# A decoder layer's second stage: four subtractions leave GpSimd, scatters and counts change

## The chip, the cores and the metric

One core of a Trainium2 chip runs the whole kernel in one launch. The metric is the device time of an execution in microseconds, as the median of several runs. A profile of one execution gives the start and the length of each instruction; its span runs from the first instruction to the last. The engines are TensorE (PE; its weight loads are PEld), VectorE (DVE), ScalarE (ACT), GpSimd (POOL) and SyncE (SP), which issues most transfers.

## The reference

Sixteen sequences of 128 tokens with 256 features pass through one decoder layer: self-attention (a linear and a windowed branch with a gate), cross-attention over a context, and a mixture of 32 experts, of which each token takes four, beside a shared expert. Each part is followed by a layer norm. Cut to what the second stage computes:

```
q, k, v = x @ Wq.T, ctx @ Wk.T, ctx @ Wv.T          # 16 heads of 16
attn = softmax(q k^T / 4)                            # 128 x 128 per head
x = layernorm(x + (attn v) @ Wo.T)
scores = sigmoid(x @ router.T)                       # 32 experts, 4 groups of 8
pick the 2 best groups, then the 4 best experts; weights = 2.5 * scores / their sum
x = layernorm(x + sum_k weight_k * expert_k(x) + shared_expert(x))
```

## The kernel before

The kernel has three stages. The first is self-attention. The second, which the change is about, does the cross-attention, the routing, the placing of each token's row in a table in DRAM that is sorted by expert (`x_rows`), and the shared expert; it also brings the experts' weights into SBUF. The third runs the experts on tiles of that table. A tile is one sequence, n = 0 to 15.

Products of float32 values are made of 16-bit ones: a value is split into a high part (its 16-bit copy, made by ScalarE) and a low part (the value less the high part, a subtraction on GpSimd or VectorE), and three products are added.

In the second stage every engine has a loop over i, and each loop calls the steps of several tiles with a lag: `scores(i - 3)` works on tile i - 3, `pow_(i - 5)` on tile i - 5, the scatters on tile i - 9. An engine runs its list strictly in order; semaphores hold a step until its data or its buffer is ready. An iteration here is one i. The lists are written by hand, and the order of uses of each PSUM bank is in `ORDERS`; `wait_turn` holds a use until the one before it in its bank has been read. Routing is done on pairs of tiles: an odd i runs scores_, groups, picks and chosen, an even i (from 8 on) runs counts, weights, places, slots_ and payload.

What one iteration does, for the steps that matter here:

- TensorE: scores, weighted (the value products), x2_T (flip of tile i - 6), q_proj, logits, k_proj, ao_T (flip of the attention output), heads_back, counts, x1_T (flip of the input), v_proj, mins_T, out_proj, scores_T. logits needs ScalarE's copy of the flipped x2 tile (tile hT, line 1495). Once i reaches 17, the shared expert follows.
- ScalarE: x1_high, we_high(i-4, 0) (three pieces of expert weights, line 1433), oT_, x2T_ (tile hT), xq_high, logits_exp, xk_high, aT_, x1T_, xv_, minT_, ao_high, c_high, four exps, xhl_high, we_high(i-6, 1) (two pieces).
- VectorE: four mins, min_parts, weights, xq_low, xk_low, places, rsx_ and ao_, scores_, st (the statistics of the layer norm, lines 1595 and 1598), groups, x2 (needs pow_), slots_, payload, picks, chosen.
- GpSimd: x1_low, a scatter, we_low(i-4, 0), a scatter, c_low, ao_low, pow_ (1 / sqrt of the variance, lines 1376 and 1378), xhl_low, a scatter, we_low(i-6, 1), a scatter. A scatter is an indirect transfer of 128 rows (line 1392).
- SyncE: the context of a tile, the expert weights in two loads per tile (line 1323), and `spread_rows`, which copies a tile's rows four times for the scatters (line 1330).

The staging tile of the expert weights has one buffer per half k. Its load waits until the low parts of the tile before it are done:

```
def expert(n, k):
    if live(n):
        wait(sp, we_lo_done[k], len(PIECES[k]) * n)
        sp.dma_start(east[:, k], experts[:, n, k]).then_inc(we_in[k], 16)
...
for i in range(NB + 7):
    context(i + 1)
    expert(i - 2, 0)
    spread_rows(i - 7)
    expert(i - 4, 1)
```

## Time and profile before

| | |
|---|---|
| Time, median of 3 runs | 777.93 us (776.02 to 780.96) |
| The profiled execution | 777.59 us |
| Its span | 775.8 us |
| Busy in the span | PE 605.5 us (78%), VectorE 511.9 (66%), ScalarE 490.0 (63%), GpSimd 517.2 (67%) |
| Second stage | from about 272 us to about 558 us of the span |
| Mean granted TensorE clock | 0.916 |

Busy is the time in which an engine ran an instruction; waiting on a semaphore isn't in it. The granted clock is 1.0 at TensorE's upper level and 0.5 at its lower one.

### The profile page before, as it was taken

The page shows a single profiled execution, that of the slowest core. Times are in us where ns is not written, and L with a number is a line of the kernel's source. Part 1 is how long each engine was busy: PE and PEld are TensorE (multiplying, and loading weights), DVE is VectorE, ACT ScalarE, POOL GpSimd, SP SyncE. Part 2 cuts the span into 40 slices and gives each one's busy share as a digit, 9 for nine tenths or more (in the row PEclk, how much of TensorE's full clock was granted, in tenths as well). Part 3 has the DMA queues.
Part 4 walks back from the last instruction along what each step waited for, and adds up shares of the span by engine and source line. Part 5 has one row for each costly group of instructions (what it writes and reads, how often), then busy time and mean ns, then how long its engine had stood idle before and what let it go on. Part 6 is the DMA issues. An engine that isn't in the chain of part 4 may idle for free.

```text
span 775.8 us, 24821 instructions
## 1 busy us (share of the span) xinstructions
PE 605.5 (78%) x8356; PEld 508.8 (66%) x8356; DVE 511.9 (66%) x2022; ACT 490.0 (63%) x1336; POOL 517.2 (67%) x667
## 2 busy tenths in 40 slices
PE   2899999999997567788787767864688777777384
PEld 1678989888886556676666656653677666666262
DVE  3988999988884235688878875671555555454364
ACT  3899999998996346877666676430455555455122
POOL 4758999999898624657877886683055555555574
PEclk9999999999998769998978998776999999999787
DMA  9310000001000022153453544356744354442194
GB/s 290 108 28 3 3 2 3 3 15 50 3 3 2 1 63 76 51 149 114 145 157 111 158 139 131 109 180 169 200 128 113 103 158 143 141 134 77 45 345 164
DMA packets 53643, 77.84 MB, mean 100 GB/s; under 512 B 8456, under 2 KB 42512, under 8 KB 52880
## 3 DMA queue, kind: packets, MB, share of 16 engines
q1 hardware_dynamic: 42768, 56.50, 24.9%
q0 software_dynamic: 7632, 16.87, 6.1%
q10 hardware_dynamic: 3120, 2.88, 1.1%
q8 instruction: 70, 1.15, 0.6%
q14 instruction: 53, 0.43, 0.2%
HBM read 48.62 MB, written 27.49 MB: 98 GB/s over the span
## 4 chain that ended last, share of the span: by engine, by line
PE 25%; POOL 13%; issue 10%; DVE 7%; ACT 5%; another core or an unknown queue 2%; DMA 1%; ACTq 0%; DVEq 0%; POOLq 0%; SPq 0%
PE bank L2298 6%; POOL x_rows L1392 4%; PE bank L1759 4%; PE bank L2269 3%; POOL we_lo L1363 3%; PE bank L2287 2%; PE bank L1908 2%; PE bank L2238 1%; PE bank L2279 1%; DVE eh L2200 1%; ACT we_hi L1433 1%; ACT pT L1465 1%; PE bank L1848 1%; POOL ya L2088 1%
## 5 line engine op out<-in xcount | busy, mean ns | idle before, releaser
L2080 POOL DMA_INDIRECT y_rows<-front,ix x95 | 93.5, 984 | 106.0 <-DVE ix L2184 82.2
L565 ACT ACTIVATE sc<-sc,mn 128x128 f32<-128x128 f32 x256 | 82.6, 416 | 2.5 <-DVE mn L781 2.5
L2105 ACT ACTIVATE gT<-bank 128x512 f16<-128x512 f16 x95 | 56.4, 595 | 27.9 <-DVE eh_lo L2188 11.6
L1392 POOL DMA_INDIRECT x_rows<-rows,slot_ix x64 | 64.3, 1005 | 14.3 <-issue 14.3
L1363 POOL TENSOR_TENSOR we_lo<-east,we_hi 128x256 f16<-128x256 f32 (+1 forms) x80 | 59.6, 772 | 0.7
L781 DVE CUSTOM_DVE_ANT_0 sc<-bank,rel 128x128 f32<-128x128 f32 x256 | 57.6, 286 | 0.8 <-issue 0.5
L2180 DVE COPY front<-bank 128x256 f32<-128x256 f32 x63 | 26.4, 419 | 42.3 <-PE bank L2298 37.0
L1552 DVE TENSOR_REDUCE mnx<-bank 128x4 f32<-128x512 f32 x64 | 39.6, 720 | 14.4 <-PE bank L1807 14.4
L790 DVE TENSOR_TENSOR pT_lo<-bank,pT_hi 128x512 f16<-128x512 f32 x64 | 43.1, 675 | 5.2 <-ACT pT_hi L572 5.0
L965 PE MATMUL bank<-hT,w_hi 128*128 128x128 f16 x384 | 41.9, 222 | 1.2 <-POOL hT L375 0.9
L1465 ACT ACTIVATE pT<-bank 128x512 f32<-128x512 f32 x64 | 33.3, 600 | 14.7 <-PE bank L1833 14.6
L572 ACT ACTIVATE pT_hi<-bank 128x512 f16<-128x512 f32 x64 | 38.5, 603 | 4.5 <-PE bank L924 4.2
L924 PE MATMUL bank<-ident,sc 128*128 128x128 f32 x256 | 39.4, 277 | 1.1 <-DVE k_lo L771 1.1
L2269 PE MATMUL bank<-we_hi,gT 128*128 x252 | 37.9, 273 | 2.9 <-issue 2.0
L2114 ACT ACTIVATE eh_hi<-bank 128x128 f16<-128x128 f32 x63 | 17.3, 274 | 36.1 <-PE bank L2298 28.8
L2287 PE MATMUL bank<-ident,hT 128*128 128x128 f16 x380 | 37.0, 219 | 1.4 <-DVE front L2178 0.7
L2279 PE MATMUL bank<-ident,eh 128*128 128x128 f32 x63 | 17.9, 284 | 25.9 <-DVE eh L2200 25.3
L1807 PE MATMUL bank<-front 32*128 32x256 f16 x384 | 15.5, 298 | 27.7 <-ACT pT L1465 22.4
L1908 PE MATMUL bank<-hT,w_hi 128*128 128x128 f16 x256 | 27.2, 235 | 8.8 <-issue 6.7
L1759 PE MATMUL bank<-w_hi,front 128*128 128x256 f16 x120 | 26.1, 319 | 9.9 <-DVE front L1706 9.9
L1352 POOL TENSOR_TENSOR front<-front 128x256 f16<-128x256 f32 x14 | 9.4, 669 | 36.4 <-ACT front L1416 36.4
L2178 DVE TENSOR_SCALAR front<-bank,hT 128x256 f32<-128x256 f32 x32 | 15.3, 479 | 25.7 <-remote 13.9
(316 smaller groups left out, 2439.9 us busy)
## 6 DMA issues: line engine op xcount, KB each, us to landing
east<-in_experts SPq DMA_DIRECT2D x32, 384.0 KB, 3.5
hT<-x_rows SPq DMA_DIRECT2D x95, 129.0 KB
rows<-xhl SPq DMA_DIRECT2D x16, 512.0 KB
hT<-y_rows SPq DMA_DIRECT2D x16, 512.0 KB, 5.5
x_rows<-pad_block SPq DMA_DIRECT2D x32, 129.0 KB, 2.5
wst<-in_wcat SPq DMA_DIRECT2D x8, 256.0 KB, 7.1
front<-in_ctx_t SPq DMA_DIRECT2D x16, 128.0 KB
out<-fin ACTq DMA_DIRECT2D x16, 128.0 KB, 4.6
```

Of the source, the lines that this page charges most:

```text
L565: done = act.activation(sc[:, g, j], sc[:, g, j], ACT.Exp, bias=mn[:, n % 2, g, j:j + 1], scale=-1.0)
L781: dve.tensor_tensor_reduce(out=sc[:, g, j], in0=sc_bank[g][:, j * P:(j + 1) * P], in1=rel[:, g, j], scale=-1.0, scalar=-NEG, op0=ALU.add, ...
L790: dve.tensor_tensor(pT_lo[:, g % 2], pT_bank[g][:].rearrange("p (h k) -> p h k", h=GH), pT_hi[:, g % 2], ALU.subtract).then_inc(pT_rd[g], 1)
L1363: pool.tensor_tensor(pair(shared.we_lo, piece, n), arrived(piece), pair(shared.we_hi, piece, n), ALU.subtract).then_inc(we_lo_done[k], 1)
L1392: pool.indirect_dma_start(shared.x_rows, bass.IndirectOffsetOnAxis(ap=slot_ix[:, n, k:k + 1], axis=0), rows4[:, q, k], None).then_inc(shar ...
L1759: last = pe.matmul(room[u][:, m * width:(m + 1) * width], lhs(x_, k, m), rhs(y_, k, m), start=first and t == 0, stop=t == 5)
L1908: done = pe.matmul(gate_up(b, j)[:, m], W[x_][:, k, col + m * P:col + (m + 1) * P], shared.xT[:, 2 * n + b, y_, k], start=t == 0, stop=t == 5)
L2080: pool.indirect_dma_start(c.y_rows, bass.IndirectOffsetOnAxis(ap=ix[:, n % IX], axis=0), yo[:, n % YO], None, bounds_check=NDEST - 1, oob_ ...
L2105: act.activation(gT[:, n % U], GT_BANK[n % len(GT_BANK)], ACT.Copy).then_inc(gt_r, 1)
L2269: done = pe.matmul(GU_BANK[n % len(GU_BANK)][:, 0:2 * EI].rearrange("p (m w) -> p m w", m=2), gT[:, n % U, x_, k], E[y_][k][:, :, bass.ds( ...
L2287: done = pe.transpose(GT_BANK[n % len(GT_BANK)][:, part, k], xg.bitcast(F16)[:, n % G, (part * KT + k) * P:(part * KT + k + 1) * P], c.ide ...
L2298: done = pe.matmul(DN_BANK[n % 2][:, 0:D].rearrange("p (h w) -> p h w", h=2), H[x_][:, n % U], E[y_][KT][:, :, bass.ds(e, EI)], start=t == ...
```

## The change

The input x and the attention output are flipped as float32 by TensorE (two transposes each instead of four of 16 bits); ScalarE copies the high part out of PSUM and VectorE subtracts the low part out of PSUM. So x1_high, x1_low, ao_high and ao_low go, and x1T_high, x1T_low, aT_high and aT_low come. The low parts of the context (c_low) and of the weight pieces 3 and 4 (we_low of the second half) move from GpSimd to VectorE. GpSimd's list is put in another order, its four scatters stand together at the head of an iteration, and they wait for the value products of tile n + 5. The mask of chosen experts and the two matrices that count it become 16-bit. XT2 leaves the bank of TX and XT for the bank of S1 and T1, and CN goes to the bank of S0 and T0. Two copies (tri16, ones16) are made by ScalarE at the end of the first stage. On VectorE xq_low, aT_low and xk_low stand ahead of weights; on TensorE ao_T stands ahead of k_proj, and x1_T ahead of counts.

```
-        ORDERS = [["S0", "LG", "T0"],
-                  ["S1", "CN", "T1"],
+        ORDERS = [["S0", "LG", "CN", "T0"],
+                  ["S1", "XT2", "T1"],
...
-                  ["TX", "XT2", "XT", "GU0"],
+                  ["TX", "XT", "GU0"],
...
-        selc = s2("selc", [P, 2, NE])
+        selc = s2("selc", [P, 2, NE], F16)
...
+        FREE_LAG = 5
...
 GpSimd
-                def we_low(n, k):
+                def we_low(n):
                     if live(n):
+                        k = 0
                         for j, piece in enumerate(PIECES[k]):
...
                         if k == 0:
+                            pool.wait_ge(xpv_ps, 2 * min(n + FREE_LAG + 1, NB))
                             pool.wait_ge(spread[q], 16 * (n // RR + 1))
...
                 for i in range(NB + 10):
-                    x1_low(i)
-                    scatter(i - 10, 2)
-                    we_low(i - 4, 0)
-                    scatter(i - 10, 3)
-                    c_low(i - 1)
-                    ao_low(i - 4)
+                    scatter(i - 9, 0)
+                    scatter(i - 9, 1)
+                    scatter(i - 9, 2)
+                    scatter(i - 9, 3)
                     pow_(i - 5)
+                    we_low(i - 4)
                     xhl_low(i - 5)
-                    scatter(i - 9, 0)
-                    we_low(i - 6, 1)
-                    scatter(i - 9, 1)
...
 ScalarE
+                def x1T_high(n):
                     if FRONT_X <= n < NB:
                         act.wait_ge(filled["XT"], n + 1)
                         wait(act, filled["XPQ"], n - 1)
-                        act.activation(x1T[:, n % 2], flipped("XT"), ACT.Copy).then_inc(emptied["XT"], 1)
+                        act.activation(x1T[:, n % 2, 0], features("XT"), ACT.Copy).then_inc(x1hi_r, 1)
...
+                def aT_high(n):
                     if live(n):
                         act.wait_ge(filled["XT2"], n + 1)
                         wait(act, filled["XWO"], n - 1)
-                        act.activation(aT[:, n % 2], flipped("XT2"), ACT.Copy).then_inc(emptied["XT2"], 1)
+                        act.activation(aT[:, n % 2, 0], features("XT2"), ACT.Copy).then_inc(aThi_r, 1)
...
                 for i in range(NB + 11):
-                    x1_high(i)
                     sh_high(i - FIRST_SH - 1)
                     we_high(i - 4, 0)
                     oT_(i - 4)
                     x2T_(i - 6)
                     xq_high(i - 2)
                     logits_exp(i - 6)
+                    aT_high(i - 5)
                     xk_high(i - 2)
-                    aT_(i - 5)
-                    x1T_(i)
+                    x1T_high(i)
                     xv_(i - 3)
                     minT_(i - 3)
-                    ao_high(i - 4)
                     c_high(i - 1)
...
 VectorE
+                def x1T_low(n):
+                    if FRONT_X <= n < NB:
+                        dve.wait_ge(x1hi_r, n + 1)
+                        dve.tensor_tensor(x1T[:, n % 2, 1], features("XT"), x1T[:, n % 2, 0], ALU.subtract).then_inc(emptied["XT"], 1)
+
+                def aT_low(n):
+                    if live(n):
+                        dve.wait_ge(aThi_r, n + 1)
+                        dve.tensor_tensor(aT[:, n % 2, 1], features("XT2"), aT[:, n % 2, 0], ALU.subtract).then_inc(emptied["XT2"], 1)
+
+                def c_low(n):
+                    if FRONT <= n < NB:
+                        dve.wait_ge(chi_r, n + 1)
...
+                        dve.tensor_tensor(c_lo[:, n % 2], cst[:, n % 2], c_hi[:, n % 2], ALU.subtract).then_inc(clo_r, 1)
+
+                def we_low(n):
+                    if live(n):
+                        k = 1
+                        for j, piece in enumerate(PIECES[k]):
+                            dve.wait_ge(we_hi_done[k], len(PIECES[k]) * n + j + 1)
+                            dve.tensor_tensor(pair(shared.we_lo, piece, n), arrived(piece), pair(shared.we_hi, piece, n), ALU.subtract
+                                              ).then_inc(we_lo_done[k], 1)
...
                     min_parts(i - 3)
+                    xq_low(i - 2)
+                    aT_low(i - 5)
+                    xk_low(i - 2)
                     weights(i - 7)
-                    xq_low(i - 2)
-                    xk_low(i - 2)
+                    x1T_low(i)
                     places(i - 7)
...
                     groups(i - 6)
+                    c_low(i - 1)
                     x2(i - 5)
...
                     chosen(i - 6)
+                    we_low(i - 6)
                     sh_add(i - FIRST_SH - 1)
...
 TensorE
-                        pe.wait_ge(x1lo_r, n + 1)
-                        flip("XT", x1[:, n % 2])
+                        for k in range(KT):
+                            last = pe.transpose(features("XT")[:, k], xs[:, n, k * P:(k + 1) * P], ident[:])
+                        last.then_inc(filled["XT"], 1)
...
-                        for at, parts in ((0, ((shared.tri, 0),)), (NE, ((shared.tri, 1), (shared.ones, 0))), (2 * NE, ((shared.ones, 0), (shared.ones, 1)))):
+                        for at, parts in ((0, ((shared.tri16, 0),)), (NE, ((shared.tri16, 1), (shared.ones16, 0))), (2 * NE, ((shared.ones16, 0), (shared.ones16, 1)))):
...
                     logits(i - 6)
+                    ao_T(i - 5)
                     k_proj(i - 2)
-                    ao_T(i - 5)
                     heads_back(i - 4)
+                    x1_T(i)
                     counts(i - 7)
-                    x1_T(i)
                     v_proj(i - 3)
```

## Rows read from the trace of the kernel before

**Rows 1.** Page, busy time and costliest groups: GpSimd and its scatters.

```profile
PE 605.5 (78%) x8356; PEld 508.8 (66%) x8356; DVE 511.9 (66%) x2022; ACT 490.0 (63%) x1336; POOL 517.2 (67%) x667
...
L1392 POOL DMA_INDIRECT x_rows<-rows,slot_ix x64 | 64.3, 1005 | 14.3 <-issue 14.3
```

**Rows 2.** Windows, iterations 6, 13 and 14: stretch, length, busy time per engine.

```profile
304.30:315.20 10.90, 8.39 (x181) 6.96 (x181) 5.79 (x14) 8.09 (x22) 5.22 (x9) 1.00 0.13 38
...
406.40:421.80 15.40, 11.06 (x191) 9.17 (x191) 12.21 (x44) 9.40 (x24) 11.20 (x15) 0.89 0.47 147
421.80:434.70 12.90, 10.00 (x184) 8.42 (x186) 10.17 (x32) 8.95 (x23) 11.21 (x15) 0.87 0.47 140
```

**Rows 3.** Timeline, hT in iteration 6; logits waiting for it in 18: start, length.

```profile
306.67 0.59 ACT L1495 ACTIVATE hT<-bank 128x512 f16<-128x512 f16 x1
...
467.10 0.20 PE L1886 MATMUL bank<-w_hi,hT 128*128 128x32 f16 x2 [2.63 <-ACT hT L1495]
```

**Rows 4.** Timeline of GpSimd, iteration 13.

```profile
413.78 1.91 POOL L1363 TENSOR_TENSOR we_lo<-east,we_hi 128x256 f16<-128x256 f32 x3
...
418.49 0.66 POOL L1352 TENSOR_TENSOR front<-front 128x256 f16<-128x256 f32 x1 [1.65 <-ACT front L1416]
...
419.75 0.23 POOL L1376 TENSOR_SCALAR xvar<-xmv 128x1 f32<-128x1 f32 x1
420.06 0.57 POOL L1378 TENSOR_TENSOR xrstd<-xvar,neghalf 128x1 f32<-128x1 f32 x1
```

**Rows 5.** SyncE's next load in the timeline; line 1323, us to landing.

```profile
415.72 0.33 SPq L1323 DMA_DIRECT2D east<-in_experts  x1
...
DMA to landing us min/median/max: 3.1/3.5/5.0
```

**Rows 6.** ScalarE: timeline of iteration 7, and the group of we_high.

```profile
316.45 1.04 ACT L1433 ACTIVATE we_hi<-east 128x256 f16<-128x256 f32 x3
...
317.84 0.62 ACT L1495 ACTIVATE hT<-bank 128x512 f16<-128x512 f16 x1
...
L1433 ACT ACTIVATE we_hi<-east 128x256 f16<-128x256 f32 (+1 forms) x80 | 31.0, 453 | 1.4 <-DMA east<-in_experts 1.4
```

**Rows 7.** Timeline of TensorE, iterations 5 and 7.

```profile
300.64 0.38 PE L1759 MATMUL bank<-w_hi,aT 128*128 128x256 f16 x2
...
318.61 0.20 PE L1886 MATMUL bank<-w_hi,hT 128*128 128x32 f16 x2 [0.47 <-ACT hT L1495]
...
321.01 0.40 PE L1767 MATMUL bank<-ident,front 128*128 128x128 f16 x4 [0.75 <-ACT aT L1483]
...
322.88 0.38 PE L1759 MATMUL bank<-w_hi,aT 128*128 128x256 f16 x2
```

**Rows 8.** Timeline of VectorE, iterations 7, 13 and 22.

```profile
320.57 0.88 DVE L1568 SCALAR_TENSOR_TENSOR front<-bank,par,front 128x256 f16<-128x256 f32 x2 [0.37 <-ACT front L1440]
321.36 0.25 DVE L1581 RECIPROCAL rsx<-bank 128x16 f32<-128x16 f32 x1
...
322.79 0.23 DVE L1612 TENSOR_TENSOR sfc<-score,rbias 128x64 f32<-128x64 f32 x1
323.35 0.43 DVE L1595 BATCH_NORM_STATS2 xstats<-bank 128x6 f32<-128x256 f32 x1 [0.33 <-PE bank L1759]
...
414.04 1.13 DVE L1663 SCALAR_TENSOR_TENSOR wt<-wraw,winv 128x64 f32<-128x64 f32 x1
...
516.65 0.21 DVE L1659 SCALAR_TENSOR_TENSOR wraw<-cout,score 128x64 f32<-128x64 f32 x1
...
517.55 0.23 DVE L1663 SCALAR_TENSOR_TENSOR wt<-wraw,winv 128x64 f32<-128x64 f32 x1
...
518.18 0.23 DVE L1672 TENSOR_TENSOR ykey<-slots,selc 128x64 f32<-128x64 f32 x1
```

**Rows 9.** Line 1706, a subtraction of SBUF tiles on VectorE: ns min/median/max.

```profile
L1706 DVE TENSOR_TENSOR front<-front x8: 685/691/693, 471.4 to 553.2; 128x512 f16<-128x512 f32 x8
```

**Rows 10.** Window, iteration 18 after logits; the granted clock is third from the end.

```profile
468.40:474.20 5.80, 5.80 (x29) 4.40 (x28) 3.08 (x11) 1.52 (x5) 2.52 (x4) 0.51 0.58 185
```

More of the change, by code:

```diff
@@ L646, in _ @@
                             act.activation(identb[:], ident[:], ACT.Copy).then_inc(idb_r, 1)
+                            act.wait_ge(rc_in, 64)
+                            act.activation(tri16[:], tri[:], ACT.Copy).then_inc(idb_r, 1)
+                            act.wait_ge(front_set, 4)
+                            act.activation(ones16[:], ones[:], ACT.Copy).then_inc(idb_r, 1)
                             for k in range(GH):
-                                act.wait_ge(front_set, 4)
                                 act.activation(pick_min[:, k], ones[:], ACT.Copy, scale=par[:, 2 + k:3 + k]).then_inc(idb_r, 1)
@@ L1345, in _ @@
                     pool.memset(t, v).then_inc(ones_set, 1)
-                def c_low(n):
-                    if FRONT <= n < NB:
-                        pool.wait_ge(chi_r, n + 1)
-                        wait(pool, filled["XPK"], n - 1)
-                        wait(pool, filled["XPV"], n - 1)
-                        pool.tensor_tensor(c_lo[:, n % 2], cst[:, n % 2], c_hi[:, n % 2], ALU.subtract).then_inc(clo_r, 1)
-                def x1_low(n):
-                    if FRONT_X <= n < NB:
-                        pool.wait_ge(x1hi_r, n + 1)
-                        pool.tensor_tensor(x1[:, n % 2, 1], xs[:, n], x1[:, n % 2, 0], ALU.subtract).then_inc(x1lo_r, 1)
-                def we_low(n, k):
+                def we_low(n):
                     if live(n):
+                        k = 0
                         for j, piece in enumerate(PIECES[k]):
@@ L1364, in we_low @@
                                                ).then_inc(we_lo_done[k], 1)
-                def ao_low(n):
-                    if live(n):
-                        pool.wait_ge(aohi_r, n + 1)
-                        pool.tensor_tensor(aox[:, n % 2, 1], ao[:, n % 2], aox[:, n % 2, 0], ALU.subtract).then_inc(aolo_r, 1)
                 def pow_(n):
@@ L1416, in c_high @@
                         act.activation(c_hi[:, n % 2], cst[:, n % 2], ACT.Copy).then_inc(chi_r, 1)
-                def x1_high(n):
-                    if FRONT_X <= n < NB:
-                        wait(act, filled["XT"], n - 1)
-                        act.activation(x1[:, n % 2, 0], xs[:, n], ACT.Copy).then_inc(x1hi_r, 1)
-                def x1T_(n):
+                def x1T_high(n):
                     if FRONT_X <= n < NB:
@@ L1471, in oT_ @@
                         act.activation(oT[:], room["OT"][:], ACT.Copy).then_inc(emptied["OT"], 1)
-                def ao_high(n):
-                    if live(n):
-                        act.wait_ge(xpv_rd, n + 1)
-                        wait(act, filled["XT2"], n - 1)
-                        act.activation(aox[:, n % 2, 0], ao[:, n % 2], ACT.Copy).then_inc(aohi_r, 1)
-                def aT_(n):
+                def aT_high(n):
                     if live(n):
@@ L1585, in ao_ @@
                         dve.wait_ge(xpv_rec, n + 1)
-                        wait(dve, aolo_r, n - 1)
+                        wait(dve, filled["XT2"], n - 1)
                         dve.tensor_tensor(ao[:, n % 2].rearrange("p (h d) -> p h d", h=NH), o_heads[:, :, 0:HD],
@@ L1721, in _ @@
                     min_parts(i - 3)
+                    xq_low(i - 2)
+                    aT_low(i - 5)
+                    xk_low(i - 2)
                     weights(i - 7)
-                    xq_low(i - 2)
-                    xk_low(i - 2)
+                    x1T_low(i)
                     places(i - 7)
-                    if i == NB + 6: dve.tensor_scalar(shared.fill_row[:], shared.count[:], -1.0, None, ALU.add).then_inc(shared.fill_r, 1)
+                    if i == NB + 6:
+                        dve.tensor_scalar(shared.fill_row[:], shared.count[:], -1.0, None, ALU.add).then_inc(shared.fill_r, 1)
                     sh_low(i - FIRST_SH - 1)
@@ L1737, in _ @@
                     chosen(i - 6)
+                    we_low(i - 6)
                     sh_add(i - FIRST_SH - 1)
-                    if i == NB + 7: layer.count_tiles(dve)
-                    if i == NB + 8: layer.add_up_tiles(dve)
-                    if i == NB + 9: layer.tables(dve)
+                    if i == NB + 7:
+                        layer.count_tiles(dve)
+                    if i == NB + 8:
+                        layer.add_up_tiles(dve)
+                    if i == NB + 9:
+                        layer.tables(dve)
                 layer.on_vector(dve)
@@ L1748, in _ @@
                 pe.wait_ge(shared.id16_r, 1)
-                pe.wait_ge(shared.idb_r, 1 + GH)
+                pe.wait_ge(shared.idb_r, 3 + GH)
                 W = (w_hi, w_lo)
@@ L1862, in ao_T @@
                         wait_turn(pe, "XT2", n)
-                        pe.wait_ge(aolo_r, n + 1)
-                        flip("XT2", aox[:, n % 2])
+                        pe.wait_ge(xpv_rd, n + 1)
+                        for k in range(KT):
+                            last = pe.transpose(features("XT2")[:, k], ao[:, n % 2, k * P:(k + 1) * P], ident[:])
+                        last.then_inc(filled["XT2"], 1)
                 def out_proj(n):
```

7 lines of the change are left out of this document (5 added, 2 removed).

## The prediction

> **What bounds the kernel now.** I read the page first, then the second stage iteration by iteration, then the engines in order of time. GpSimd is busy 67% of the span and its two largest groups lie in the second stage; one scatter takes about 1.0 us [rows 1]. The windows give the length of an iteration: 10.9 us before any routing, and 15.4 and 12.9 for an even and an odd iteration once scatters run; VectorE is busy 12.2 and 10.2 of these, GpSimd 11.2 in both [rows 2]. So the stage is not one saturated engine but a ring of short waits. To measure it I take the end of ScalarE's copy of the flipped x2 tile (tile hT): it ends at 307.26 in iteration 6 and just ahead of 467.10 in iteration 18 [rows 3], 159.7 us for twelve iterations, 13.3 each.
>
> The reader should look at one more thing: where GpSimd's `we_low(n, 0)` stands. In iteration 13 it runs from 413.78 to 415.69, then come c_low at 418.49 and pow_, which ends at 420.63 [rows 4]. Its end is what SyncE waits for (the staging tile `east[:, 0]` is single): the next 384 KB load is issued 0.03 us later and lands after a median of 3.5 us (3.1 to 5.0) [rows 5], about 419.2. ScalarE wants that load at the head of its next iteration, which begins at 421.8 [rows 2], at least 2.6 us later. So today the load is hidden, because `we_low(n, 0)` comes early in GpSimd's list.
>
> **The change, part by part.** *GpSimd loses* four subtractions (x1_low, ao_low, c_low, we_low of pieces 3 and 4): 3.8 us an iteration, none of which I count as a gain, as its queue isn't what ends last once it is shorter. *GpSimd's order*: all four scatters first, then pow_, then `we_low(n, 0)`, then xhl_low. Here is the point: pow_(i-5) waits for the statistics of iteration i, so everything queued behind it waits too, and that is now `we_low(n, 0)`; SyncE waits for that, and behind the load stands ScalarE, whose `we_high(i-4, 0)` comes ahead of oT_, x2T_ and everything else in its list. This closes a ring that every iteration must go round, from 6 on:
>
> 1. load of `east[:, 0]`: 3.5 us [rows 5];
> 2. ScalarE: three we_high, oT, hT: from 316.45 to 318.46 in iteration 7, 2.0 us [rows 6];
> 3. from hT to the end of the statistics, by the later of two routes. TensorE: logits at 318.61 to the last product of out_proj at 323.26, less the 0.75 us that x1_T waited for bank 5 (XT2 leaves that bank), is 3.9, and statistics of 0.65 make 4.7 [rows 7, 8]. VectorE: xk_low ends 3.0 after hT; ao_T is now ahead of k_proj on TensorE, +0.2; then x1T_low 0.35, rsx and ao 0.6 and statistics 0.65: 4.8 for a plain iteration. In odd ones scores_ stands between (from rsx to the end of sfc 1.66, so 1.0 more): 5.8. In even ones weights and places stand there, 1.76 undisturbed (516.65 to 518.41): 6.5; one of their steps alone took 1.13 instead of 0.23 beside GpSimd's work, so 7.4 is the other bound and I take 7.0, as the scatters run just then [rows 8];
> 4. pow_: 0.88 from the start of xvar to the end of xrstd [rows 4], 0.97 with the hand-over;
> 5. three we_low: 1.92 [rows 4].
>
> The fixed steps make 8.4, so a plain iteration is 13.2, an odd one 14.2, an even one 15.4. From iteration 6 to 18 there are one, six and five of them: 13.2 + 85.2 + 77.0 = 175.4 us. The ring begins in iteration 5: its out_proj ended at 301.0 [rows 7]; 0.75 earlier without the wait of x1_T, then statistics, pow_, we_low, load and step 2 give hT at 309.3 instead of 307.3. In all 309.3 + 175.4 = 484.7 against 467.0: **+17.7 us**.
>
> *VectorE gains* x1T_low and aT_low out of PSUM, c_low, and we_low of pieces 3 and 4. The 128x512 subtraction of this form took 0.69 in all its eight instances [rows 9], the narrower ones I put at 0.4: 2.3 us an iteration, about 2.0 with overlap. On the ring's path only x1T_low lies (counted); aT_low ends while k_proj runs. The rest runs after the statistics, where an iteration of 14 us has room: 22.4 busy per pair [rows 2] plus 4 is 26.4 of 29.6. In the shared part (iterations 18 to 22) that room is missing: we_low stands ahead of sh_add and sh_mult, 1.0 each in iterations 19 and 20.
> *The wait of the scatters for the value products*: behind it wait pow_ and all of GpSimd's list. The products come some 3 us into TensorE's iteration; four scatters are 4 to 5 us, and the statistics come later. Ahead of it is a longer wait: SyncE's copy of rows (512 KB) is issued right behind the east load, 0.9 MB together, which lands after 3.5 us if it is as quick as the load alone, and after 8.2 at the load's pace (384 KB in 3.5) [rows 5]; with four scatters 7.5 to 13 us pass from we_low to pow_, against 11 in the ring (14.2 less pow_ and we_low): hidden in most of that span, with up to 2 us more an iteration at the far end. No row shows when rows land; I take the middle, 10.
> *Counts in 16 bits* take perhaps 0.7 off TensorE in even iterations, which is the shorter route there: nothing, and 0.6 in iteration 18. *fp32 transposes*: two for four; four of 16 bits take 0.40 [rows 7]; taken as equal, bounds 0 to 0.4, hidden by VectorE's route. *Banks*: T1 now waits for aT_low, T0 for places; both end by the time out_proj does. *ScalarE* saves an fp16 copy and half a flip copy per path, but it waits for the load: nothing. Two 128x128 copies at the end of the first stage: 0 to 1.2 us by its 128x512 rows [rows 6]; 0.3. Tail and front together: **+1.7**.
>
> *The clock.* In iteration 18 TensorE stood 2.63 us before logits, and in the 5.8 us after that it was granted 0.51, the lower of its two levels, 1.2 GHz [rows 3, 10]. In the ring TensorE has done its scores and q_proj and stands some 3 us at the same place in every iteration. At the lower level all but the first 1.2 us of the route doubles, 2.7 more; it passes VectorE's by 1.7 in odd, 1.0 in even, 2.6 in plain iterations: 17.5 at most, 0 at least. After shorter gaps the clock did not always fall; I take a third, **+6**.
>
> Sum: the profiled execution, 777.6 (span 775.8 and 1.8 around it, 0.3 under the median), + 17.7 + 1.7 + 6 = **803 us**. Its own range: 793 with undisturbed weights and the clock up, 816 with the clock down throughout.
>
> **A rule against the change.** The steps of weights have two SBUF inputs or one, and stretched from 0.23 to 1.13 beside GpSimd; the 128x512 subtraction, two SBUF inputs as well, never stretched [rows 8, 9]. The Trainium skill, "SBUF — State Buffer", section "Who interferes with whom", says that a VectorE instruction with two SBUF inputs and a GpSimd instruction that reads SBUF exclude each other, and that the one issued first holds the port to its end. By that rule c_low, now issued right behind the statistics in even iterations, would hold pow_ up for its 0.4 us: five times, 805 by my estimate; by the rows of the subtraction it need not.
>
> **The rivals.**
> *The ring doesn't close and the relief shows* (faster). Then VectorE sets the pace: 26.4 busy per pair, less half of what GpSimd's instructions stretched (each pair has some 3 us), plus 1.2 of waits: 26 to 27.6 against 28.3. Over nine iterations 3 to 10 us less, 3 less for the bank 5 wait in four early ones, 1.7 back: 769. For it: GpSimd loses the most work, and it is busy 11.2 of each iteration now [rows 1, 2]. Against it: it needs the ring under 13.3, so step 3 under 4.8, which only a plain iteration has.
> *The ring closes but is shorter*: loads at their 3.1, weights undisturbed, fewer stretched steps: 0.7 less per iteration and the clock up: 787. For it: all ends are in rows; against: they must come together. With more of this it is no change at all.
> *The scatter wait ends last*: rows land at the far end, 8.2 us, and pow_ waits for the scatters: 2 us on nine iterations with scatters, which alone make 821. For it: two transfers back to back in one queue, and TensorE's slower route hides none of it; against: it needs the far end every time.
>
> **How the numbers follow.** About 1% (7.8 us) is what a measurement can tell from no change. Forecast's ring 793 to 816: 0.64; over 816: 0.06; a shorter ring, 786 to 793: 0.10; within 1%, 770 to 786: 0.10; faster, at 769 or below: 0.10. So slower 0.80, same 0.10, faster 0.10; 776 to 816 leaves out 0.2.
>
> **What would show it.** ScalarE idle before we_hi (piece 0 to 2), released by the east load, some 3 us in each of the iterations 6 to 19, where now it is 1.4 us in all [rows 6]; SyncE's east load issued right behind a we_low that follows xrstd; GpSimd with long waits for xmv; TensorE waiting for hT ahead of logits; iterations 6 and 7 at 13 to 14 us instead of 11. If ScalarE does not wait there, the ring is wrong and with it the sign.

## The result and the profile after

The changed kernel takes 805.42 us (median of 10 runs, 801.66 to 808.61), the kernel before 777.36 beside it: a ratio of 1.035, 95% interval 1.033 to 1.038. It is 28 us slower. The profiled execution took 804.1 us with a span of 802.3.

The page after, busy time and three of its costliest groups, against [rows 1, 6]. GpSimd is relieved as intended, from 517 to 462 us. But ScalarE's `we_high` now stands 37.9 us ahead of its copies, always for the east load, where it was 1.4 us:

```profile
PE 607.0 (76%) x8258; PEld 510.1 (64%) x8258; DVE 533.7 (67%) x2097; ACT 475.3 (59%) x1309; POOL 462.2 (58%) x592
...
L1382 POOL DMA_INDIRECT x_rows<-rows,slot_ix x64 | 64.0, 1000 | 80.6 <-issue 37.3
...
L1414 ACT ACTIVATE we_hi<-east 128x256 f16<-128x256 f32 (+1 forms) x80 | 31.4, 453 | 37.9 <-DMA east<-in_experts 37.9
L1365 POOL TENSOR_SCALAR xvar<-xmv 128x1 f32<-128x1 f32 x16 | 4.4, 276 | 74.2 <-DVE xmv L1596 74.0
```

The windows of iterations 6, 13 and 14 after, each from one `we_high` to the next (length, busy time of PE, PEld, DVE, ACT, POOL, granted clock, DMA share, GB/s). Counted from hT of iteration 6, as all iterations here, the even one of [rows 2], 15.40, is iteration 14 and the odd one 15; [rows 2, 4, 8] count these two one lower, as 13 and 14. So iteration 6 is 3.2 us longer than before, an odd one 2.7 and an even one 1.4; TensorE and GpSimd are emptier, and the granted clock is lower:

```profile
304.79:318.87 14.08, 9.57 (x177) 8.33 (x177) 7.33 (x17) 8.12 (x21) 3.43 (x6) 0.88 0.20 51
413.46:429.05 15.59, 11.14 (x175) 9.72 (x176) 12.76 (x49) 8.23 (x22) 7.49 (x10) 0.79 0.44 138
429.05:445.87 16.82, 10.78 (x185) 8.90 (x184) 12.44 (x38) 8.03 (x22) 7.67 (x10) 0.80 0.38 121
```

The ring, once round, in the timeline after, from hT of iteration 12 to hT of iteration 13 (start, length, engine, line; in brackets the idle time before it and what ended it). It answers to [rows 3 to 6]:

```profile
399.15 0.59 ACT L1470 ACTIVATE hT<-bank 128x512 f16<-128x512 f16 x1
399.88 0.21 PE L1895 MATMUL bank<-w_hi,hT 128*128 128x32 f16 x2 [3.81 <-ACT hT L1470]
...
403.01 0.88 DVE L1541 SCALAR_TENSOR_TENSOR front<-bank,par,front 128x256 f16<-128x256 f32 x2 [1.42 <-ACT front L1421]
...
407.01 0.18 DVE L1596 BATCH_NORM_AGGREGATE xmv<-xstats 128x2 f32<-128x6 f32 x1
407.12 0.42 DVE L1565 TENSOR_TENSOR front<-front 128x256 f16<-128x256 f32 x1
407.28 0.34 POOL L1365 TENSOR_SCALAR xvar<-xmv 128x1 f32<-128x1 f32 x1 [2.43 <-DVE xmv L1596]
407.71 0.57 POOL L1367 TENSOR_TENSOR xrstd<-xvar,neghalf 128x1 f32<-128x1 f32 x1
408.26 1.92 POOL L1357 TENSOR_TENSOR we_lo<-east,we_hi 128x256 f16<-128x256 f32 x3
...
410.21 0.33 SPq L1328 DMA_DIRECT2D east<-in_experts  x1
...
413.46 1.03 ACT L1414 ACTIVATE we_hi<-east 128x256 f16<-128x256 f32 x3 [2.84 <-DMA east<-in_experts]
...
414.88 0.59 ACT L1470 ACTIVATE hT<-bank 128x512 f16<-128x512 f16 x1
```

From the statistics on each step starts within 0.1 us of the end of the one before it: pow_, `we_low`, the load 0.03 us behind it, `we_high`, hT. (c_low, line 1565, stands beside the ring.) The way from hT to the statistics is step 3 of the prediction; the section on why the prediction was right takes it up. In the same timeline hT of iteration 6 starts at 306.21 and that of iteration 18 at 494.31: 188.1 us for twelve iterations, 15.7 each, against 13.3 in [rows 3]. That is 28.4 us; iteration 6 is reached 0.5 us earlier, and from hT of iteration 18 to the end it takes 1.4 us less than before. Together 26.5, the difference of the two spans.

The waits of ScalarE and TensorE after, in the second stage (300 to 490 us): who waited for whom, us in all, times, longest. It is twelve waits of each, one in each iteration from 6 to 17:

```profile
ACT we_hi L1414 <- DMA east<-in_experts: 37.9, 12, 3.9
...
PE bank L1895 <- ACT hT L1470: 31.9, 12, 3.8
```

### The profile page after: what moved, and what is told of

It reads as the page before. It is cut to its first block, busy times and chain, and to the rows that moved or that the text cites. A ratio compares the mean times of both kernels' runs of the same rounds, so it can differ in the third digit from the quotient of the medians.

```text
span 802.3 us, 24587 instructions
## 1 busy us (share of the span) xinstructions
PE 607.0 (76%) x8258; PEld 510.1 (64%) x8258; DVE 533.7 (67%) x2097; ACT 475.3 (59%) x1309; POOL 462.2 (58%) x592
## 4 chain that ended last, share of the span: by engine, by line
PE 25%; DVE 12%; issue 7%; POOL 6%; DMA 6%; ACT 5%; another core or an unknown queue 3%; DVEq 0%; ACTq 0%; POOLq 0%; SPq 0%
PE bank L2307 6%; DMA east<-in_experts 5%; PE bank L1765 5%; PE bank L2278 3%; POOL we_lo L1357 3%; PE bank L2296 2%; PE bank L2247 2%; PE bank L2288 1%; PE bank L1917 1%; ACT we_hi L1414 1%; POOL xrstd L1367 1%; DVE eh L2209 1%; ACT hT L1470 1%; POOL ya L2097 1%
## 5 line engine op out<-in xcount | busy, mean ns | idle before, releaser
L1414 ACT ACTIVATE we_hi<-east 128x256 f16<-128x256 f32 (+1 forms) x80 | 31.4, 453 | 37.9 <-DMA east<-in_experts 37.9
L1365 POOL TENSOR_SCALAR xvar<-xmv 128x1 f32<-128x1 f32 x16 | 4.4, 276 | 74.2 <-DVE xmv L1596 74.0
L1765 PE MATMUL bank<-w_hi,front 128*128 128x256 f16 x120 | 29.3, 350 | 19.9 <-DVE front L1704 19.9
L969 PE MATMUL bank<-hT,w_hi 128*128 128x128 f16 x384 | 41.5, 221 | 1.2 <-POOL hT L376 0.9
L2278 PE MATMUL bank<-we_hi,gT 128*128 x252 | 37.9, 273 | 3.3 <-issue 2.3
L1837 PE MATMUL bank<-front 32*128 32x128 f16 x768 | 30.1, 226 | 10.5 <-ACT minT L1440 8.3
L1357 POOL TENSOR_TENSOR we_lo<-east,we_hi 128x256 f16<-128x256 f32 x48 | 31.7, 684 | 10.2 <-ACT we_hi L1414 10.2
```

The costliest lines, as they stand in the source:

```text
L969: last = pe.matmul(room[u][:, m * P:(m + 1) * P], w[:, k, col + m * P:col + (m + 1) * P], hT[:, n, hp, k], start=t == 0 and not bias, stop ...
L1357: pool.tensor_tensor(pair(shared.we_lo, piece, n), arrived(piece), pair(shared.we_hi, piece, n), ALU.subtract).then_inc(we_lo_done[k], 1)
L1765: last = pe.matmul(room[u][:, m * width:(m + 1) * width], lhs(x_, k, m), rhs(y_, k, m), start=first and t == 0, stop=t == 5)
L2278: done = pe.matmul(GU_BANK[n % len(GU_BANK)][:, 0:2 * EI].rearrange("p (m w) -> p m w", m=2), gT[:, n % U, x_, k], E[y_][k][:, :, bass.ds( ...
```

## The experiments

Twelve versions, timed beside the kernel before on the same chip. The ratio is to the kernel before.

| version | median us | ratio (95% interval) |
|---|---|---|
| changed kernel | 805.4 | 1.035 (1.033 to 1.038) |
| 1: we_low first | 792.1 | 1.017 (1.012 to 1.022) |
| 2: before, we_low behind pow_ | 816.8 | 1.056 (1.049 to 1.062) |
| 3: no wait for the products | 807.3 | 1.039 (1.036 to 1.043) |
| 4: we_high later | 783.7 | 1.007 (1.005 to 1.010) |
| 5: scatters spaced | 778.1 | 0.996 (0.993 to 0.998) |
| 6: scatters last | 806.9 | 1.036 (1.032 to 1.040) |
| 7: before, scatters together | 790.9 | 1.013 (1.010 to 1.016) |
| 8: TensorE filled | 821.8 | 1.053 (1.050 to 1.056) |
| 9: 5, and we_low of pieces 3, 4 back | 770.3 | 0.987 (0.982 to 0.993) |
| 10: 9, and c_low back | 770.6 | 0.989 (0.982 to 0.996) |
| 11: ring, scatters in pairs | 810.4 | 1.040 (1.034 to 1.046) |
| 12: 9, weights later | 774.9 | 0.995 (0.993 to 0.997) |

### Is it the ring? Versions 1 to 4 and 11

**Version 1**, on GpSimd:

```diff
+                    we_low(i - 4)
                     scatter(i - 9, 0)
...
                     pow_(i - 5)
-                    we_low(i - 4)
```

> The changed kernel with one step moved on GpSimd: we_low of iteration i goes from behind pow_ to the head of the list, ahead of the scatters; nothing else differs. Theory (the ring through we_low, the load of east[:, 0] and ScalarE's we_high): the load is issued some 3 us into the iteration and is hidden, ScalarE's wait ahead of we_high falls from some 3 us per iteration to nothing, the twelve iterations from 6 to 18 go from 15.7 to some 13 us each, and the time is 772 us (764 to 780), at or under the kernel before. Rival (VectorE's added work or the fp32 transposes set the pace, and the wait of ScalarE is only where the delay shows): the wait moves to another engine and the time stays at 795 or above.

Measured: 792.1. ScalarE's wait for the east load is gone and 13 us with it, but the time misses the range by 12, and ScalarE now stands up to 2.5 us beside the scatters, longer than anywhere beside them in the changed kernel (1.8), for which see versions 5 to 7.

**Version 2**, one line of the change alone in the kernel before:

```diff
-                    we_low(i - 4, 0)
                     scatter(i - 10, 3)
...
                     pow_(i - 5)
+                    we_low(i - 4, 0)
```

> The kernel before with one step moved on GpSimd: we_low(i - 4, 0) goes from the head of the list to right behind pow_. Theory: this alone closes the ring. From hT to the end of pow_ the kernel before takes 7.0 to 10.8 us, mean 8.7; with we_low 1.9, the load 3.5 and ScalarE 2.0 that is 16.1 per iteration against 13.3, less what pow_ gains because less is queued ahead of it: 20 to 34 us slower, 798 to 812. Rival (the loss is from VectorE's new work): within 8 us of the kernel before, 770 to 786.

Measured: 816.8, 39 us over the kernel before by the medians and 43 by the ratio, more than expected: the twelve iterations took 189.3 us (hT ends at 312.25 in iteration 6, at 501.54 in iteration 18), and it was already 5 us late at iteration 6. Its waits show the mark of the ring:

```profile
ACT we_hi L1433 <- DMA east<-in_experts: 38.0, 12, 4.9
```

So the moved line is enough for the whole loss; the rest of the change gives a part of it back.

**Version 3:**

```diff
-                            pool.wait_ge(xpv_ps, 2 * min(n + FREE_LAG + 1, NB))
```

> The changed kernel without the wait of the scatters for the value products. Theory: the products of the same iteration end some 6 us before statistics that pow_ waits for, and rows land later than the products, so the wait never ends last: 805 us, 802 to 808. Rival (the scatter wait holds pow_ and with it the ring): 797 or less.

Measured: 807.3, an interval that overlaps that of the changed kernel. The wait that the change adds ends last nowhere.

**Version 4**, on ScalarE:

```diff
-                    we_high(i - 4, 0)
                     oT_(i - 4)
...
                     c_high(i - 1)
+                    we_high(i - 4, 0)
                     exps(i - 3, 0)
```

> The changed kernel with one step moved on ScalarE: we_high(i - 4, 0) goes from the head of the list to behind c_high, ahead of the exponentials. GpSimd's order stays: we_low still waits behind pow_. Theory (it is the ring, and any link can be cut): the load has the whole of the next iteration's first half to land, no wait of ScalarE ahead of oT and hT is left, and the time is 772 us (764 to 782). If only GpSimd's order as such cost the time (pow_ or the scatters late): 795 or above.

Measured: 783.7. GpSimd's order is untouched, the ring is cut at another link, and 22 us of the 28 are gone. It lies 2 us above the expected range, again with longer stands beside the scatters, up to 3.8 us.

**Version 11** keeps the ring and takes the four scatters apart:

```diff
                     scatter(i - 9, 1)
-                    scatter(i - 9, 2)
-                    scatter(i - 9, 3)
                     pow_(i - 5)
...
                     xhl_low(i - 5)
+                    scatter(i - 9, 2)
+                    scatter(i - 9, 3)
```

> The changed kernel with the ring closed as it is (we_low behind pow_), but the scatters two and two: scatters 0 and 1, pow_, we_low, xhl_low, scatters 2 and 3. Theory (the ring is the loss, the stands beside four scatters in a row cost little as long as the ring is closed, since ScalarE stands for the load anyway): ScalarE still waits some 3 us an iteration for the east load, its stands without a named releaser vanish, 802 us (797 to 806). Rival (the stands are most of the loss): 790 or less.

Measured: 810.4, 4 above the range in the median, no faster than the changed kernel. The wait for the load is as it was:

```profile
ACT we_hi L1414 <- DMA east<-in_experts: 37.6, 12, 3.7
```

While the ring is closed, taking the scatters apart gains nothing.

### What stands in the way once it is open? Versions 5 to 7

In version 1 GpSimd's four scatters run back to back. The timeline of version 1, iteration 14: the third and fourth scatter, the copies of xk on ScalarE (their last product on TensorE ended at 420.2), then who was late for that:

```profile
420.16 0.96 POOL L1382 DMA_INDIRECT x_rows<-rows,slot_ix  x1 [0.30 <-issue]
...
421.42 0.96 POOL L1382 DMA_INDIRECT x_rows<-rows,slot_ix  x1 [0.30 <-issue]
...
423.18 0.84 ACT L1421 ACTIVATE front<-bank,par 128x256 f16<-128x256 f32 x2 [2.51 <-remote]
...
424.13 0.88 DVE L1541 SCALAR_TENSOR_TENSOR front<-bank,par,front 128x256 f16<-128x256 f32 x2 [3.00 <-ACT front L1421]
...
426.68 0.19 DVE L1669 TENSOR_TENSOR count<-bank,count 128x32 f32<-128x32 f32 x1
...
426.97 0.39 PE L1837 MATMUL bank<-front 32*128 32x128 f16 x4 [4.11 <-issue]
```

"remote" means that the profile found no instruction that ended just ahead of the signal (semaphore) that ended the wait. The trace has that signal: here it is the one of k_proj's last product on TensorE, and it came at 423.15, 2.9 us after the end that the trace gives the product. So it is in all 54 such stands between 300 and 490 us in the changed kernel (six) and versions 1, 4, 6 and 7: each was ended by a signal of TensorE's products, 1.5 to 4.7 us behind their ends, and none by one of another engine. What is late is TensorE; ScalarE and VectorE only wait for it. ScalarE stands until 1.8 us after the start of the fourth scatter; xk_low, weights and places follow, and scores_T on TensorE, which needs the bank that places empties, stands 4.1 us. In version 4 TensorE itself goes step by step beside the scatters, and ScalarE gets its go-ahead only at the end. The timeline of version 4, iteration 13, and the window from the first scatter to that go-ahead:

```profile
407.52 0.30 PE L1837 MATMUL bank<-front 32*128 32x128 f16 x4 [0.44 <-issue]
...
407.96 0.96 POOL L1382 DMA_INDIRECT x_rows<-rows,slot_ix  x1 [0.30 <-issue]
...
408.27 0.24 PE L1837 MATMUL bank<-front 32*128 32x128 f16 x2 [0.44 <-issue]
...
408.98 0.21 PE L1840 MATMUL bank<-minT,pick_min 32*128 32x128 bf16 x1 [0.47 <-issue]
...
409.95 0.60 ACT L1446 ACTIVATE pT<-bank 128x512 f32<-128x512 f32 x1 [3.32 <-remote]
...
404.04:409.93 5.89, 4.02 (x62) 2.96 (x61) 5.15 (x25) 2.38 (x8) 4.87 (x7) 0.96 0.26 93
```

Two theories: the scatters back to back do it (A), or loads and scatters together, which in version 1 fill the transfer engines (B).

**Version 5**, on GpSimd (`first` holds the three pieces):

```diff
+                    we_low(i - 4, first[0:1])
                     scatter(i - 9, 0)
+                    we_low(i - 4, first[1:2])
                     scatter(i - 9, 1)
+                    we_low(i - 4, first[2:])
                     scatter(i - 9, 2)
-                    scatter(i - 9, 3)
                     pow_(i - 5)
-                    we_low(i - 4)
                     xhl_low(i - 5)
+                    scatter(i - 9, 3)
```

> The changed kernel with GpSimd's list of an iteration reordered: the three pieces of we_low come first, each followed by one scatter, then pow_, xhl_low and the fourth scatter. So the ring is open, as in the version with we_low first (792 us), but no four scatters run back to back. In that version ScalarE stands up to 2.5 us with no releaser that the trace names beside four scatters back to back; in the version with we_high later (784 us) ScalarE stands up to 3.8 us and TensorE's transposed scores go step by step, in the same place. Theory A (four scatters back to back make TensorE and ScalarE stand): these stands vanish and the time is 768 us (760 to 776). Theory B (it is the loads and the scatters together on the transfer engines, which are fully busy there): the stands stay, since loads and scatters still overlap, 783 to 792.

Measured: 778.1, and not one stand of ScalarE without a named releaser is left. This alone doesn't settle it, as loads and scatters overlap less here than in version 1 (DMA share 0.54 from 418.64 to 426.50, around four scatters, against 0.96 from 417.50 to 423.20 in version 1). Version 4 does: its stands came at a share of 0.26, the second number from the end of its window above, so full transfer engines aren't needed for them. So A, not B; but the time is 2 us above its range, and for that the windows give a reason, which version 9 tests (iterations 11 to 16 of version 5): VectorE, third in the row, is busy 74.9 of 81.5 us, and 86% of the chain that ended last lies on it.

```profile
366.60:448.10 81.50, 60.92 (x1075) 51.31 (x1075) 74.93 (x252) 48.50 (x127) 48.55 (x61) 0.87 0.50 146
```

**Version 6**, on GpSimd: `we_low`, `pow_`, `xhl_low`, then the four scatters.

> The changed kernel with GpSimd's list as we_low, pow_, xhl_low, then four scatters back to back. The ring is open; the scatters run at the end of an iteration and into the next, some 5 us apart from the east and rows loads. Theory A (scatters back to back): stands with no named releaser move to wherever the scatters now fall, and the time is 778 to 792. Theory B (loads and scatters together): the stands go, 765 to 776.

Measured: 806.9. The ring is open, and nothing is won: the stands moved to oT and hT at the head of ScalarE's list (21.9 us ahead of oT between 300 and 490 us, the longest 5.2). A's direction, and worse than A's range.

**Version 7**, the kernel before with this list on GpSimd:

```diff
                     x1_low(i)
-                    scatter(i - 10, 2)
                     we_low(i - 4, 0)
-                    scatter(i - 10, 3)
+                    scatter(i - 9, 0)
+                    scatter(i - 9, 1)
+                    scatter(i - 9, 2)
+                    scatter(i - 9, 3)
                     c_low(i - 1)
                     ao_low(i - 4)
                     pow_(i - 5)
                     xhl_low(i - 5)
-                    scatter(i - 9, 0)
                     we_low(i - 6, 1)
-                    scatter(i - 9, 1)
```

> The kernel before with only the four scatters put together: GpSimd's list is x1_low, we_low of the first pieces, four scatters of tile i - 9 back to back, c_low, ao_low, pow_, xhl_low, we_low of the others. No ring, since we_low stays early. Theory A (scatters back to back): stands of ScalarE with no named releaser appear, of which the kernel before has none, and it is 5 to 15 us slower, 782 to 793. Theory B: within 4 us of the kernel before, 773 to 781. A delay of pow_ by the scatters ahead of it, up to 2 us an iteration, would show as pow_ starting right behind c_low and ao_low.

Measured: 790.9, 1.3% slower, with the stands, of which the kernel before has none. Its timeline, iteration 13, the fourth scatter and ScalarE, and iteration 14, VectorE at the counts:

```profile
409.57 0.96 POOL L1392 DMA_INDIRECT x_rows<-rows,slot_ix  x1 [0.30 <-issue]
...
411.67 1.57 ACT L1465 ACTIVATE pT<-bank 128x512 f32<-128x512 f32 x3 [3.09 <-remote]
...
425.02 0.23 DVE L1669 TENSOR_TENSOR slots<-bank,count 128x64 f32<-128x64 f32 x1 [1.92 <-remote]
```

In nine iterations ScalarE stands 2.4 to 3.6 us, and every time it goes on 1.9 to 2.1 us after the start of the fourth scatter. pow_ ended 0.7 us later on average too (9.2 us after hT against 8.6 before, iterations 6 to 17), so how much of the 10 us is the stands alone isn't separated.

### The clock: version 8

```diff
+                        if n >= 4:
+                            for _ in range(4):
...
+                                            pe.matmul(room["XPQ"][:, m * P:(m + 1) * P], W[x_][:, k, C_XQ + m * P:C_XQ + (m + 1) * P],
+                                                      x1T[:, n % 2, y_, k], start=True, stop=True)
                         products("XPQ", ...)
```

> The changed kernel with TensorE kept busy while it stands: from tile 4 on q_proj runs its 12 products four more times ahead of the real ones (some 2.7 us at the upper level), in the gap in which TensorE waits for hT. The ring stays closed. Theory (the lower clock behind the stand lengthens the ring's way from hT to the statistics by about 1 us): the granted clock of the second stage rises from 0.81 towards 0.95 and twelve iterations lose 0.7 to 1.0 us each, 795 us (791 to 799). Rival (VectorE's route hides it): the clock rises and the time stays, 802 to 808. If the products end behind hT they delay logits and it is slower.

Measured: 821.8, so as a whole it failed. Iterations 6 to 8, before the first scatter, are what it was made for. The windows from hT of iteration 6 to hT of iteration 8, after and in version 8, the granted clock third from the end:

```profile
306.80:336.59 29.79, 20.60 (x354) 17.50 (x354) 20.45 (x65) 16.36 (x43) 6.93 (x12) 0.84 0.22 58
```

```profile
304.89:332.67 27.78, 23.26 (x450) 20.44 (x450) 20.20 (x65) 16.07 (x44) 7.16 (x12) 0.94 0.22 60
```

The ring is still closed there, the clock is up, and three iterations take 42.5 us (13.0, 14.8, 14.8) instead of 45.4 (14.1, 15.7, 15.6): 0.95 each. Once scatters run, the filler turns against itself: in iteration 13 the real products ended at 419.8, 1.7 us behind hT, and ScalarE's copy of them came to lie beside the four scatters (418.18 to 423.07). Timeline of version 8, iteration 13:

```profile
421.76 0.38 ACT L1427 ACTIVATE front<-bank 128x256 f16<-128x256 f32 x1 [3.72 <-remote]
```

### A version that beats both: 9, 10 and 12

**Version 9** gives part of VectorE's new work back to GpSimd, on top of version 5:

```diff
                     xhl_low(i - 5)
+                    we_low(i - 6, 1, ...)
                     scatter(i - 9, 3)
...
                     chosen(i - 6)
-                    we_low(i - 6)
```

> The version with spaced scatters (778 us), with we_low of pieces 3 and 4 given back to GpSimd, between xhl_low and the fourth scatter. Theory (with the ring open and the scatters apart, VectorE is the bound: busy 12.6 of 13.35 us in an iteration): it loses 1.0 to 1.8 us an iteration there, and the time falls by 10 to 16 us, to 766 (760 to 770). Rival (GpSimd's longer list delays the next pieces of we_low and pow_): 775 or more.

Measured: 770.3, just above the range; 1.3% faster than the kernel before and 0.9% faster than version 5. But the theory's 1.0 to 1.8 us an iteration did not come. The window of iterations 11 to 16 of version 9, against the one of version 5 above:

```profile
365.00:445.00 80.00, 63.30 (x1078) 51.79 (x1077) 70.00 (x241) 48.23 (x126) 57.78 (x73) 0.80 0.47 148
```

VectorE lost 4.9 us of work and the six iterations 1.4 us, 0.2 each; most of the rest of the gain came later in the kernel, which the theory had not said. In the chain that ended last TensorE now has 47% of these iterations and VectorE 29%, and the granted clock is 0.80 where it was 0.87. So VectorE was the bound in version 5, with TensorE close behind it.

**Version 10** moves c_low as well, from VectorE to GpSimd, between pow_ and xhl_low.

> As the version with we_low of pieces 3 and 4 back on GpSimd, and c_low there too, between pow_ and xhl_low, where GpSimd waits for ScalarE anyway. Theory (VectorE is the bound): another 0.4 us of VectorE an iteration, 3 to 5 us less, 762 (756 to 768). Rival: no gain over the version without it, or a loss, since xhl_low comes later.

Measured: 770.6, no further gain; the theory's 3 to 5 us did not come. VectorE was no longer the bound there.

**Version 12** looked at what was next in version 9. Its timeline, iteration 12: TensorE stands ahead of scores_T until VectorE's places are through.

```profile
384.56 0.19 DVE L1672 TENSOR_TENSOR count<-bank,count 128x32 f32<-128x32 f32 x1
...
384.85 0.34 PE L1839 MATMUL bank<-front 32*128 32x128 f16 x6 [1.61 <-issue]
```

```diff
-                    weights(i - 7)
                     x1T_low(i)
...
                     x2(i - 5)
+                    weights(i - 7)
                     slots_(i - 7)
```

> The version with we_low of pieces 3 and 4 back on GpSimd (770 us), with weights(i - 7) moved on VectorE from ahead of x1T_low to behind x2. In that version TensorE stands 1.0 to 1.6 us in every even iteration ahead of scores_T, until the end of places on VectorE, and even iterations take 14.0 to 14.6 us against 10.9 to 12.6 for odd ones. Theory (weights, 1.3 us, stands on the way to places, to scores_T and to the statistics): even iterations lose about 1.3 us, seven of them, 761 us (756 to 766). Rival (VectorE is full anyway, so that an order of its steps moves nothing): 768 to 772.

Measured: 774.9, a miss of the theory and of the rival: slower than version 9 by the medians, with intervals that just touch. From hT of iteration 9 to that of iteration 17 it took 103.0 us, version 9 105.8; then it lost 5.2 us to iteration 21 and 3.5 after that. Why the later part got longer stays open.

## Why the prediction was right, and where it wasn't

**The ring** is the cause. One moved line closes it in the kernel before (version 2), two different cuts open it (versions 1 and 4), and without a cut nothing helps (versions 3 and 11). Its steps, means of the twelve iterations from 6 to 17, read off the timelines of ScalarE, VectorE and GpSimd as differences of ends:

| step | predicted | measured |
|---|---|---|
| 1 load | 3.5 | 3.55 |
| 2 ScalarE, to the end of hT | 2.0 | 2.0 |
| 3 to the statistics, plain | 4.8 | 5.85 (one iteration) |
| 3, odd | 5.8 | 6.96 |
| 3, even | 7.0 | 7.57 |
| 4 pow_ | 0.97 | 1.03 |
| 5 three we_low | 1.92 | 1.98 |

**The term that failed is step 3, and with it the clock.** Of the 12.7 us by which the ring of 188.1 exceeds the 175.4 without the clock, 10.9 are step 3. I took TensorE's and VectorE's routes as two, of which the later counts, put the clock on TensorE's alone, and took a third of the bound, 6 us. They are one route: xk_low on VectorE waits for ScalarE's copy of xk, and that for k_proj on TensorE, now behind ao_T. In iteration 12 xk_low starts 3.3 us after the end of hT and ends 4.1 after it, not 3.0. TensorE runs just that stretch at the lower level (1.2 GHz), after its stand of 3.8 and 3.1 us. Windows after, from the end of hT to xk_low, iterations 12 and 13, then 4.2 us from the end of hT in iterations 14 to 16:

```profile
399.74:403.90 4.16, 4.02 (x35) 3.73 (x36) 2.04 (x7) 2.08 (x6) 3.02 (x4) 0.50 0.26 86
415.47:419.60 4.13, 3.99 (x33) 3.78 (x34) 2.01 (x7) 2.07 (x6) 3.07 (x4) 0.59 0.30 98
...
431.04:435.24 4.20, 3.88 (x46) 3.35 (x46) 1.27 (x4) 1.99 (x7) 3.08 (x4) 1.00 0.21 73
447.87:452.07 4.20, 3.86 (x41) 3.29 (x41) 1.73 (x5) 2.08 (x6) 3.09 (x4) 1.00 0.21 71
464.21:468.41 4.20, 3.66 (x44) 3.13 (x44) 1.87 (x6) 1.69 (x5) 3.15 (x4) 1.00 0.17 63
```

With TensorE kept busy (version 8, iterations 6 to 8) step 3 took 4.75, 6.59 and 6.55 us, within 0.8 of my 4.8, 5.8 and 7.0, and an iteration 0.95 less. There the clock is shown to be the cause: 2.6 of the 2.9 us that step 3 was short in these three. Version 2 points the same way: of its odd iterations from 7 to 17 two (11 and 15) had the clock at 1.00 just behind hT and took 5.54 us both, the others had 0.50 to 0.65 and took 6.16 to 7.46.

For the other nine iterations, in which scatters run, the cause of 8.0 us of the shortfall stays open: the lower clock, or stands beside the scatters. In iterations 14 to 16 the clock stayed at its upper level, as the windows show, and step 3 still took 8.10, 6.87 and 6.99 us; at the lower level even ones took 7.24 to 8.07 and odd ones 6.67 to 7.38. In these three, and in iteration 10, ScalarE stood 0.6 to 1.8 us at a time beside or just behind the scatters for TensorE's products, as in versions 1, 4, 6 and 7. The prediction had no such stands, and no run takes the clock and the scatters apart there.

The bound of 17.5 us for the clock was also added up wrong. In even iterations TensorE's 7.4 passes the 7.0 that I took for VectorE by 0.4 and not by 1.0; with 1.6 in odd and 2.6 in the plain one the bound is 14.2, and a third of it 4.7. The reading that GpSimd's two largest groups lie in the second stage is wrong too, but enters no sum: its largest, line 2080, 93.5 us, runs from 564 to 731 us, in the third.

**Start and tail** hid that. I let the ring begin with hT of iteration 6 at 309.3; it was 306.8. I added 1.7 for tail and front; from hT of iteration 18 to the end it is 1.4 less. So 803 came out near 804.1 because 6.7 us too little in the ring and 5.6 too much elsewhere nearly cancel. The ring was foreseen; that the number came so close is luck.

**The wait of the scatters** was rightly put at nothing. After, the copy of rows landed 4.6 us after its issue in the median (3.3 to 5.4), nearer to the quick end of my 3.5 to 8.2, so the scatters were through 0.8 to 3.0 us ahead of the end of the statistics in the ring. As a wait of pow_ they cost nothing.

**A rule against the change.** The Trainium skill, "SBUF — State Buffer", section "Who interferes with whom", says that a VectorE instruction with two SBUF inputs and a GpSimd instruction that reads SBUF exclude each other, the one issued first holding on. I doubted it because the 128x512 subtraction had never stretched [rows 9]. The timeline after agrees with it: in iteration 13 c_low, issued 0.09 us behind a we_low on GpSimd, took 0.84 instead of 0.42, and so in every odd iteration of the ring from 7 to 15.

```profile
423.22 2.10 POOL L1357 TENSOR_TENSOR we_lo<-east,we_hi 128x256 f16<-128x256 f32 x3
423.31 0.84 DVE L1565 TENSOR_TENSOR front<-front 128x256 f16<-128x256 f32 x1
```

The 128x512 subtractions of `we_low` on VectorE stretched too, from 0.69 to 1.16 us in version 5. Of the eight of [rows 9] none stretched; GpSimd ran nothing beside four of them and only a scatter beside the other four. The price I drew from the rule, 0.4 us in each even iteration, was too high there: beside c_low xvar took 0.34 instead of 0.22, and pow_ 0.12 more, as in the ring above. But I had missed the odd ones: from 7 to 15 the three `we_low` on GpSimd, with c_low beside them, took 2.1 us instead of 1.9. Together that is about 1.6 us in the twelve iterations, near the 2 us of the price, by another split.

**The rivals.** That the relief shows (769) needed the ring open, and then more than I saw: versions 1, 4 and 5 have it open and take 792, 784 and 778. Ahead of VectorE's limit came the stands of TensorE beside four scatters in a row, which cost about 9 us from version 4 to version 5 (1.007 to 0.996, though the two cut the ring at different links). My sum had scatters only as a delay of pow_. In the changed kernel they cost nothing that version 11 could find. Only with some of VectorE's work given back, in version 9, is the rival's 769 about reached. The shorter ring (787) needed a shorter load and step 3; the load took 3.55 and step 3 was longer.

**The signs** I named were there: twelve waits of ScalarE ahead of we_high, of up to 3.9 us (iterations 6 to 17; I had said 6 to 19), the load issued right behind a we_low that follows xrstd, TensorE waiting for hT. Iterations 6 and 7 took 14.1 and 15.7 us from hT to hT, the second more than the 14 that I named.

## What to carry to other kernels

When a step is moved back in an engine's list, follow what its end releases, not what the engine saves: here a 1.9 us subtraction behind a wait pushed a 3.5 us load onto the path, because its consumer stands at the head of another engine's list. A ring like that is found by writing the steps down in a circle, proved by moving one line alone, and opened at whichever link is cheapest. Where a wait makes TensorE stand, price the work behind it at both levels of the clock, through every engine that waits for that work.

## What the runs showed of the hardware

Beside four indirect scatters in a row on GpSimd, mostly 1.27 us from start to start, TensorE is held up, though it has no transfer of its own to wait for there. In version 7 ScalarE's instructions behind TensorE's products (nine, after waits of 2.4 to 3.6 us) and VectorE's (four, 1.9 to 2.6 us) started only 1.9 to 2.1 us after the start of the fourth scatter. In version 4 TensorE itself advanced in steps with gaps of 0.4 to 0.5 us, with the transfer engines busy 0.26. With a subtraction of some 0.7 us between them, 1.9 to 2.1 us from start to start (version 5), or two and two (version 11), no such stand was there. Whether TensorE's products or only their signals came late isn't settled, as the ends of products are modelled in the trace; nor is what in the chip held them.
